# Second layer norm, self-attention, third layer norm and router in one stage, with a region of 4096 rows for each expert

**Trace summary.** The page is one execution under the profiler, slowest core; times in us unless marked ns, Lnnn a source line. Parts: engine busy times, 40 slices in busy tenths (PEclk is TensorE's granted clock), DMA queues, the critical chain, the costliest instruction groups (busy, mean ns, idle before and its releaser), DMA issues. The chain is left out here.

```text
span 3558.0 us, 94637 instructions
## 1 busy us (share of the span) xinstructions
PE 3208.0 (90%) x37447; PEld 2531.4 (71%) x37447; DVE 1983.9 (56%) x3752; ACT 1562.7 (44%) x3120; POOL 1203.3 (34%) x1010
## 2 busy tenths in 40 slices
PE   8669999999999994699997528999999999999996
PEld 6547777777777773577776517777888788787885
DVE  5135454545454546445545204777777777777775
ACT  3235454454454442343441114555555555555542
POOL 1012222222222221212112352555554554555543
PEclk9789999999999996899996559999999999999997
DMA  4551211212121215422212253444434444444531
GB/s 154 194 189 58 60 57 55 63 54 59 55 62 53 65 42 226 194 72 85 83 48 89 102 214 100 157 152 157 163 130 156 141 155 149 158 150 159 164 105 47
DMA packets 263252, 407.02 MB, mean 114 GB/s; under 512 B 85859, under 2 KB 151524, under 8 KB 248422
## 3 DMA queue, kind: packets, MB, share of 16 engines
q1 hardware_dynamic: 226982, 288.95, 25.3%
q10 hardware_dynamic: 18752, 63.25, 4.6%
q0 software_dynamic: 17280, 51.41, 3.9%
HBM read 288.48 MB, written 121.32 MB: 115 GB/s over the span
## 5 line engine op out<-in xcount | busy, mean ns | idle before, releaser
L1877 PE MATMUL e_bank_k<-e_xt,e_w 128*128 128x512 f32 x1824 | 498.4, 411 | 2.4 <-ACT e_kt L2148 2.4
L1797 POOL TENSOR_TENSOR e_w<-e_raw,e_w 128x1024 fp32r<-128x1024 f32 x152 | 366.6, 2436 | 156.5 <-ACT e_w L2117 156.1
L627 PE MATMUL c_bank_k<-c_cth,c_wk 128*128 128x512 f32 x1536 | 416.0, 412 | 0.8 <-DVE c_vend L920 0.8
L627 PE MATMUL c_bank_k<-c_wv,c_cth 128*128 128x512 f32 x1536 | 413.8, 410 | 0.0
L1877 PEld LDWEIGHTS e_bank_k<-e_xt,e_w 128*128 128x128 f32 x1824 | 324.8, 190 | 75.8 <-issue 9.4
L788 ACT ACTIVATE c_probs<-c_bank_s,c_negmax 128x257 f32<-128x257 f32 x512 | 237.1, 474 | 287.7 <-DVE c_negmax L874 240.3
L868 DVE COPY c_v<-c_bank_k 128x512 f32<-128x512 f32 x256 | 177.0, 691 | 292.5 <-PE c_bank_k L627 290.6
L627 PEld LDWEIGHTS c_bank_k<-c_cth,c_wk 128*128 128x128 f32 x1536 | 271.7, 190 | 82.7 <-issue 26.4
L627 PEld LDWEIGHTS c_bank_k<-c_wv,c_cth 128*128 128x128 f32 x1536 | 269.5, 188 | 80.2 <-issue 26.0
L2175 ACT ACTIVATE e_ex<-e_ex 128x512 f32<-128x512 f32 x304 | 189.9, 630 | 249.6 <-DVE e_ex L2352 248.9
L1877 PE MATMUL e_bank_k<-e_w,e_oth 128*128 128x512 f32 x912 | 244.5, 411 | 7.2 <-POOL e_oth L1824 7.2
(11 more groups left out here) (242 smaller groups left out, 5931.4 us busy)
## 6 DMA issues: line engine op xcount, KB each, us to landing
e_raw<-w SPq DMA_DIRECT2D x76, 1024.0 KB, 6.3
e_vw<-values_scratch SPq DMA_DIRECT2D x152, 256.0 KB, 4.0
c_ct<-ctx_t SPq DMA_DIRECT2D x128, 256.0 KB, 3.2
rows_scratch<-c_pad ACTq DMA_DIRECT2D x4, 5168.0 KB, 21.3
e_xr<-rows_scratch SPq DMA_DIRECT2D x19, 1024.0 KB, 5.4
values_scratch<-e_vs SPq DMA_DIRECT2D x76, 256.0 KB, 2.0
xn_scratch<-n_xt ACTq DMA_DIRECT2D x16, 1024.0 KB, 5.9
a_xn<-xn_scratch ACTq DMA_DIRECT2D x16, 1024.0 KB, 6.8
```

What stands on the lines that cost most here:

```text
L627: last = nc.tensor.matmul(bank_k[k][:], lhs, rhs, start=(c == 0 and q == 0), stop=(c == CC - 1 and q == 2))
L1797: nc.gpsimd.tensor_tensor(w[m][1][:, c], raw[RAW[m]][:, c], w[m][0][:, c].bitcast(F32), ALU.subtract).then_inc(s_w_split, 1)
L1877: last = nc.tensor.matmul(bank_k[bank][:], lhs, rhs, start=(c == 0 and q == 0), stop=(c == C - 1 and q == 2))
```

**Timings so far.**

| what | value |
|---|---|
| median of 3 runs | 3556.13 us (3551.16 to 3560.32) |
| the profiled execution: own time, span | 3559.76 us, 3558.0 us |
| TensorE matmul busy | 3208.0 us, 90% |
| VectorE busy | 1983.9 us, 56% |
| ScalarE busy | 1562.7 us, 44% |
| GpSimd busy | 1203.3 us, 34% |
| mean granted TensorE clock | 0.938 |

**Computes.**

```python
x = x + cross_attention(layernorm(x), ctx)      # 16 heads of 32
x = x + self_attention(layernorm(x))            # 16 heads of 32, within a sequence of 32 rows
h = layernorm(x)
probs = softmax(h @ router_w + router_b)        # 4 experts
_, top2 = top_k(probs, 2)
for e in range(4):                              # each expert is an attention with weights of its own
    member = (top2 == e).any(-1)
    w_tok = where(member, probs[..., e], 0)
    out += scatter_by_order(w_tok * attention_e(rows of h with member, within their sequence))
x = x + out
```

**Change tried.**

`norm_phase` "n1", `attention_phase` and `route_phase` are replaced by one stage, `self_phase`. In supertile `s` it does the self-attention of `s`, the layer norm and transposes of supertile `s + 2`, the third layer norm of the rows of `s`, and the logits, ranks and indirect stores of supertile `s - 1`. `xn_scratch` goes; the rows of the second layer norm stay on the chip. Keys are no longer laid out in blocks with zeros between (`kb`): the scores take four times as many matmuls of a quarter of the contraction, in two halves with a wait between, and both score banks serve one tile. The two score banks also take the transposes, the logits and the ranks in turn.

Ranks need the number of earlier rows of each expert. With a region of 4096 rows for each expert they are known supertile by supertile (`run`), and `rows_scratch` has 17,984 rows. `moe_phase` reads the first row of each supertile from a table.

```diff
+REGIONS = EXPERTS * TOK + (EXPERTS - 1) * N + 2 * HALO
...
             for k in range(4):
-                lo = k * (COMP // 4)
-                for a, b in ((lo, lo + 2432), (lo + 2432, lo + COMP // 4)):
+                lo = k * (REGIONS // 4)
+                for a, b in ((lo, lo + 4480), (lo + 4480, lo + REGIONS // 4)):
                     rows = min(P, b - a)
                     act.dma_start(comp_d[a:b].rearrange("(k p) c -> p k c", p=rows),
                                   bc_mid(pad[0:rows], (b - a) // rows)).then_inc(s_pad_out, 16)
...
-                    pe.wait_ge(s_s_free[t % 2], (SUP // 2) * i + t // 2 + 1)
-                    for g in range(C):
-                        for q in range(TILE_SEQ):
-                            last = nc.tensor.matmul(
-                                bank_s[t % 2][LQ * q:LQ * q + LQ, g * P:(g + 1) * P],
-                                qt[:, g, t * P + LQ * q:t * P + LQ * q + LQ], kb[:, g, t * TILE_SEQ + q, :, :],
-                                start=True, stop=True, skip_group_check=True)
+                    due(pe, s_shift, i)
+                    for odd in range(2):
+                        if odd:
+                            pe.wait_ge(s_scores_half, i + 1)
+                        for g in range(C):
+                            for q in range(TILE_SEQ):
+                                at = slice(t * P + LQ * q, t * P + LQ * q + LQ)
+                                for k in range(2):
+                                    r = 2 * odd + k
+                                    head = slice(DH * r, DH * r + DH)
+                                    col = odd * P + g * LQ
+                                    last = nc.tensor.matmul(bank_s[k][LQ * q:LQ * q + LQ, col:col + LQ],
+                                                            qt[head, g, at], kt[head, g, at],
+                                                            start=True, stop=True, skip_group_check=True)
+                        last.then_inc(s_scores if odd else s_scores_half, 1)
...
+                for t in range(SUP):          # TensorE, supertile s, with m = s - 1
+                    values(t)
+                    scores(t)
                 queries(0)
                 sums(0)
                 queries(1)
+                turn_routed(m, 0)
                 sums(1)
                 queries(2)
+                turn_routed(m, 1)
+                logits(m, 0)
                 project(0)
+                turn_routed(m, 2)
+                logits(m, 1)
                 sums(2)
                 queries(3)
+                turn_routed(m, 3)
+                logits(m, 2)
                 project(1)
+                turn_rows(s + 2, 0)
+                logits(m, 3)
                 sums(3)
                 keys(0)
+                turn_rows(s + 2, 1)
                 project(2)
+                turn_rows(s + 2, 2)
                 keys(1)
+                turn_rows(s + 2, 3)
                 project(3)
+                ranks(m)
                 keys(2)
                 keys(3)
...
+            def scatter(s):               # GpSimd
+                pool.wait_ge(s_place, 2 * s + 2)
+                pool.wait_ge(s_weight, s + 1)
+                pool.wait_ge(s_row, SUP * s + SUP)
+                pool.wait_ge(s_meta, 10 + 3 * s + 3)
+                for t in range(SUP):
+                    for k in range(2):
+                        nc.gpsimd.indirect_dma_start(comp_d, bass.IndirectOffsetOnAxis(ap=place[:, k, t:t + 1], axis=0),
+                                                     rows[s % 2][:, t, :], None).then_inc(s_put, 16)
...
+                output_lo(s, 3)
+                row(s, 1)
+                row(s, 2)
+                if s:
+                    scatter(s - 1)
+                row(s, 3)
+            scatter(LAST)
...
             def load_rows(n):             # moe_phase
-                sp.dma_start(xr[:], comp_d[bass.ds(n * N + HALO, N), 0:D].rearrange("(t p) d -> p t d", p=P))\
+                sp.dma_start(xr[:], comp_d[bass.ds(first_row(n) + HALO, N), 0:D].rearrange("(t p) d -> p t d", p=P))\
                     .then_inc(s_xr_in, 16)
...
-    norm_phase(nc, "n1", x1_d, xn_d)
-    attention_phase(nc, "a", 1, SELF_SCALE, w[2:6].rearrange("(l m) p c n -> l m p c n", m=4), bias_p[1:2],
-                    bias_o[1:2].unsqueeze(1), xn_d, x1_d, out_t)
-    route_phase(nc, out_t, r_w, r_b.broadcast_to([P, EXPERTS]), comp_d, table_d, expert_d)
+    self_phase(nc, SELF_SCALE, w[2:6], bias_p[1], bias_o[1:2], x1_d, out_t, r_w, r_b.broadcast_to([P, EXPERTS]),
+               comp_d, table_d, expert_d)
```

More of the change, by code:

```diff
@@ L949, in _, with self_phase, use, place_in @@
             residual(TILES - 1)
-def attention_phase(nc, tag, layers, scale, w_d, bias_d, bo_d, xn_d, x_d, y_d, routed=None):
+def self_phase(nc, scale, w_d, bias_d, bo_d, x_d, y_d, rw_d, rb_d, comp_d, tab_d, exp_d):
+    Q, K, V, O = range(4)
+    LAST = SUPERS - 1
+    VALUES, QUERIES, PROJECT, KEYS = range(2, 6)
+    HI, LO = 9, 16
+    BIG = 65536.0
+    SE = SUP * EXPERTS
+    CONSTS = 20
+    def use(s, what):
+        return 4 * s + (VALUES + 1 if s == LAST and what == PROJECT else what)
+    spot = {}
+    spots = [0, 0]
+    sides = []
+    def place_in(bank, key):
+        spot[key] = (bank, spots[bank])
+        spots[bank] += 1
+    for n in range(2):
+        for t in range(SUP):
+            place_in(0, ("rows", n, t))
+    for s in range(SUPERS + 1):
+        sides.append(tuple(spots))
+        if s:
+            for t in range(SUP):
+                place_in(0, ("routed", s - 1, t))
+            place_in(1, ("logits", s - 1))
+            place_in(1, ("ranks", s - 1))
+        if s + 2 < SUPERS:
+            for t in range(SUP):
+                place_in(0, ("rows", s + 2, t))
+    place_in(1, ("counts",))
@@ L970, in attention_phase @@
[L970 to L978, removed]
@@ L1030, in use @@
-        def use(i, what, final=False):
-            return 4 * i + (VALUES + 1 if final and what == PROJECT else what)
-        block = ctx.enter_context(nc.Block())
[L1036 to L1054, removed]
+        w = [[sb(f"a_w{m}_{k}", [P, C, D], F32R) for k in range(2)] for m in range(4)]
@@ new lines, in self_phase @@
+        bias_qk = sb("a_bias_qk", [P, 2, C])
+        bias_v = sb("a_bias_v", [P, C])
+        bias_q = sb("a_bias_q", [P, C])
+        bo = sb("a_bo", [P, D])
+        xi = sb("a_xi", [P, SUP, D])
+        xn = [[sb(f"a_xn{b}_{k}", [P, C, N], F32R) for k in range(2)] for b in range(2)]
+        qt = sb("a_qt", [P, C, N])
+        kt = sb("a_kt", [P, C, N])
+        v = sb("a_v", [P, SUP, D])
+        ex = [sb(f"a_ex{b}", [P, H, LQ]) for b in range(2)]
+        negmax = [sb(f"a_negmax{b}", [P, H]) for b in range(2)]
@@ new lines, in self_phase @@
+        total = sb("a_total", [P, H])
+        inv = [sb(f"a_inv{b}", [P, H]) for b in range(2)]
+        pt = [sb(f"a_pt{b}", [P, H, P]) for b in range(2)]
+        ot = sb("a_ot", [P, C, P])
+        oth = [[sb(f"a_oth{b}_{k}", [P, C, P], F32R) for k in range(2)] for b in range(2)]
+        x = [sb(f"a_x{b}", [P, D]) for b in range(2)]
+        y = [sb(f"a_y{b}", [P, D]) for b in range(2)]
+        power = sb("a_power", [P, SUP])
+        stats = sb("a_stats", [P, SUP, 6])
+        mv = sb("a_mv", [P, SUP, 2])
@@ new lines, in self_phase @@
+        rstd = sb("a_rstd", [P, SUP])
+        rows = [sb(f"r_rows{b}", [P, SUP, ROW]) for b in range(2)]
+        xt = [sb(f"r_xt{b}", [P, C, P]) for b in range(2)]
+        y_stats = [sb(f"r_stats{b}", [P, 6]) for b in range(2)]
+        y_mv = [sb(f"r_mv{b}", [P, 2]) for b in range(2)]
+        y_rstd = [sb(f"r_rstd{b}", [P, 1]) for b in range(2)]
+        rw = sb("r_rw", [P, C, EXPERTS])
+        rb = sb("r_rb", [P, EXPERTS])
+        ident = sb("r_ident", [P, P])
+        ones = sb("r_ones", [P, P])
@@ new lines, in self_phase @@
+        tied = sb("r_tied", [P, SUP, EXPERTS, EXPERTS])
+        rank = sb("r_rank", [P, SUP, EXPERTS])
+        member = sb("r_member", [P, EXPERTS, SUP])
+        away = sb("r_away", [P, EXPERTS, SUP])
+        before = sb("r_before", [P, EXPERTS, SUP])
+        run = sb("r_run", [P, EXPERTS])
+        pos = sb("r_pos", [P, EXPERTS, SUP])
+        first_pos = sb("r_first_pos", [P, EXPERTS, SUP])
+        last_pos = sb("r_last_pos", [P, EXPERTS, SUP])
+        place_f = sb("r_place_f", [P, 2, SUP])
@@ new lines, in self_phase @@
+        place = sb("r_place", [P, 2, SUP], U32)
+        over = sb("r_over", [P, EXPERTS, SUPERS])
+        used = sb("r_used", [P, EXPERTS])
+        start = sb("r_start", [P, EXPERTS])
+        reached = sb("r_reached", [P, SUPS, EXPERTS - 1])
+        owner = sb("r_owner", [P, SUPS + 2])
+        same = sb("r_same", [P, SUPS + 1])
+        tab = sb("r_tab", [P, SUPS, 8])
+        own_start = sb("r_own_start", [P, SUPS, EXPERTS])
+        first_sup = sb("r_first_sup", [P, SUPS])
+        where = sb("r_where", [P, 2, SUPS])
@@ new lines, in self_phase @@
```

(319 more changed lines are left out.)

795 lines of the change are left out of this document (266 added, 529 removed).

**Effect.** Faster: a run takes 2.3% less time than it did.

The changed kernel takes 3472.98 us (median of 4 runs, 3471.52 to 3477.02) against 3557.47 us before (median of 4). The ratio is 0.9767, 95% interval 0.9750 to 0.9784: 84.5 us less.

What follows compares the result with a forecast made beforehand. The prediction took TensorE to bound the self-attention, with gaps before and behind it that fusing mostly removes: 3556 - 67 - 147 + 110 + 42 = 3494 us, stated as 3490 us, between 3440 and 3545 in 8 cases of 10.

Steps and rivals of the forecast that it cites:

- The tail: Behind the self-attention: last ranks, twice eight stores, VectorE steps, barrier and first load keep 57 us, saving 147.
- The padding: Scratch fill ahead of the first exponentials: rows grow 1.84 times, ScalarE's 47.4 us become some 90, 42 us more.
- The head: Ahead of the self-attention: one load, statistics, GpSimd's normalising and first transposes keep 26 us, saving 67.
- TensorE's added work and waits in the stage: Fused self-attention stage: transposes, logits, scores, ranks and some 15 us of waits for VectorE add 110 us.
- Transposes: Work TensorE takes over in the fused stage: 64 tile transposes at 0.60 us, 38 us.
- Logits: Work TensorE takes over in the fused stage: some 0.9 us a tile at full clock, 30 us.
- Scores: Self-attention scores: 128 records, 1.5 us a tile plus a wait between halves, against 1.08 before, 22 us.
- Ranks: Work TensorE takes over in the fused stage: ranks cost 5 us.
- the 15 allowed: Fused stage: some 15 us of TensorE waits for VectorE, whose queue grows.
- The way to the other side: Fused stage: longer queues hold TensorE 10 us in each of 8 supertiles, about 3575 us; slower by over 0.3%: 0.08.

**Why the prediction was right.**

The kernel became 84.5 us faster, 3557.5 to 3473.0 us, where 3490 us and a gain of some 66 us were forecast. **The main cause of the measured outcome is that layer norm, logits, ranks and stores now run beside a self-attention that TensorE sets. This takes 204.4 us out of two stretches in which TensorE waited (93.5 to 36.2 us ahead of the self-attention, 204.1 to 57.0 us behind it) and puts 75.8 us of mostly TensorE work into the stage; 44 us of the balance are lost again to a larger padding, whose issue blocks ScalarE.** With the logits done twice the stage grew by 25.9 us and TensorE's work in it by 26.7 us, so TensorE sets it. With the 48 stores inside the stage moved behind the last ranks, to the other 16, and into a scratch that the experts do not read, the stretch behind the self-attention grew from 57.0 to 117.7 us, while the stage shrank by only 3.8 us. With the larger padding alone the kernel before took 45.1 us more. The 57 us saved ahead of the self-attention, and what was saved behind it beside the stores, are read from the two traces; no run takes them apart.

Step by step:

- **The tail, from the last output product of the self-attention to the experts' first work, forecast to keep 57 us of 204 and save 147.** Measured 57.0 us, a saving of 147.1. Its parts were those named: two groups of eight stores on GpSimd, one before and one behind the last tile's row, small VectorE steps, barrier and first load. Only the stores had a price of their own, 20 us; that the whole agrees so closely is luck in part. Lines of the changed kernel's timeline:

```profile
1979.18 0.96 POOL L1231 DMA_INDIRECT rows_scratch<-r_rows,r_place  x1 [0.30 <-issue]
1983.70 2.08 POOL L1221 TENSOR_SCALAR r_rows<-a_y,r_mv,r_rstd 128x512 f32<-128x512 f32 x1
1985.84 1.12 PE L1339 MATMUL a_bank_s<-r_ident,r_rows 128*128 128x128 f32 x4 [10.15 <-POOL r_rows L1221]
1997.02 1.10 POOL L1231 DMA_INDIRECT rows_scratch<-r_rows,r_place  x1 [11.24 <-DVE r_place L1706]
2006.07 0.96 POOL L1231 DMA_INDIRECT rows_scratch<-r_rows,r_place  x1 [0.30 <-issue]
2022.89 1.08 PE L2287 MATMUL e_bank_t<-e_ident,e_xr 128*128 128x128 f32 x4 [26.69 <-DMA e_xr<-rows_scratch]
```

  Of the 147.1 us, 60.7 are the 48 stores. Most of the other 86 is TensorE's: before, the transposes and logits of a tile, for 32 tiles in a row, were spaced by 2.45 us in a stretch with a granted clock of 0.51 (1.2 GHz); 28 of these tiles, 69 us at that spacing, now lie in the stage, at 0.98, for some 1.3 us each. Two lines of the kernel before, the transposes of one tile and of the next (its logits run between them):

```profile
1923.33 1.09 PE L2749 MATMUL r_turned<-r_ident,r_rows 128*128 128x128 f32 x4
1925.78 1.09 PE L2749 MATMUL r_turned<-r_ident,r_rows 128*128 128x128 f32 x4
```

- **The padding, forecast at 42 us more on the path by the ratio of the rows, 1.84.** (47.4 us at that ratio are 87, which the forecast rounded up to 90.) Measured 44.0 us in the changed kernel and 45.1 us alone; TensorE's wait behind it grew from 45.7 to 90.6 us. The eight issues take 94.8 us for 39.1 MB, 413 GB/s, where the DMA engines moved 400 GB/s from 176.6 to 249.9 us: about the pace of the transfer itself. With the same rows issued in 64 small DMAs between the work of the cross-attention, each 0.32 to 0.54 us of the queue, the wait fell to 2.6 us and the kernel took 3383.2 us, 89.8 us less; about half of that is the wait that the kernel before had already. The Trainium skill, page "DMA: Bandwidth & Descriptors", section "Issuing engines are not separate DMA queues", calls the time on the sequencer to initiate a DMA "usually small relative to the DMA itself"; here the large ones, 9,520 KB each, took up to 23.8 us to issue against 32.1 us to land, so the measurement decides, and the sentence holds only for the small ones, 612 KB at 0.32 to 0.39 us against 4.4 us to land.
- **The head, from the last product of the cross-attention to the first query product, forecast to keep 26 us of 93.5 and save 67.** Measured 36.2 us, a saving of 57.3; this term was mis-sized by 10 us. The load of the first rows, issued within 2 us of four weight loads, took 13.3 us from issue to first use. GpSimd normalises a tile in 2.07 us (8.26 us for four), where VectorE took 0.54 us for that in the stage it replaces; and the four transposes share one bank, the last three waiting 1.56 us each until the tile before is read:

```profile
1408.18 0.38 SPq L1130 DMA_DIRECT2D a_xi<-x_scratch  x1
1421.53 2.47 DVE L1635 BATCH_NORM_STATS2 a_stats<-a_xi 128x6 f32<-128x512 f32 x4 [16.58 <-DMA a_xi<-x_scratch]
1424.37 2.14 POOL L1180 TENSOR_SCALAR a_rstd<-a_mv 128x4 f32<-128x4 f32 x1 [15.48 <-DVE a_mv L1638]
1427.73 8.26 POOL L1185 TENSOR_SCALAR a_xi<-a_xi,a_mv,a_rstd 128x512 f32<-128x512 f32 x4
1437.91 1.09 PE L1327 MATMUL a_bank_s<-r_ident,a_xi 128*128 128x128 f32 x4 [1.56 <-DVEq L1649]
1440.41 4.81 PE L1310 MATMUL a_bank_p<-a_xn,a_w 128*128 128x512 f32 x11 [1.41 <-DVE a_xn L1646]
```

- **TensorE's added work and waits in the stage, forecast at 110 us.** Measured 75.8 us; this term was mis-sized by 34 us, and it is the largest miss. Transposes were priced by the length of their piece, 0.60 us for each of 64 tiles, 38 us. They are spaced by some 0.42 us (0.36 ahead of a product, 0.43 ahead of logits), and 56 tiles lie inside the stage: 23.5 us. Logits: 28 tiles at 0.85, 23.8 us against 30. Scores: 1.50 us a tile against 1.01 us of the same spacing before, 32 tiles, 15.7 us against 22. Ranks: 7 at 0.36, 2.5 us against 5. TensorE's idle time rose from 9.5 to 14.5 us, 5 us against the 15 allowed. The sum is 70.5 us. The busy time of the large products, the same in number, rose by another 4.2 us, from 387.3 to 391.5; why is open. Two lines of the changed kernel for the 0.36, and two of the kernel before for the 1.01:

```profile
1646.24 0.60 PE L1327 MATMUL a_bank_s<-r_ident,a_xi 128*128 128x128 f32 x4
1646.60 3.06 PE L1310 MATMUL a_bank_p<-a_w,a_oth 128*128 128x512 f32 x12
1659.56 1.08 PE L1197 MATMUL a_bank_s<-a_kb,a_qt 128*32 128x128 f32 x32
1660.57 3.07 PE L1174 MATMUL a_bank_p<-a_xn,a_w 128*128 128x512 f32 x12
```

- **The way to the other side, a TensorE held back by VectorE's and GpSimd's queues through the one pair of score banks, 10 us in each supertile.** It did not happen: TensorE is busy 511.0 of 525.5 us, and all its waits at the scores (L1400) there are 3.8 us. The waits in the stage that concern the scores (us in total, times, longest us):

```profile
PE a_bank_s L1400 <- PE a_bank_s L1400: 2.1, 5, 0.6
PE a_bank_s L1400 <- DVE a_ex L1720: 1.2, 1, 1.2
PE a_bank_s L1400 <- issue: 0.5, 2, 0.3
```

The misses have opposite signs, +10 and -34 us, and with the padding's +2 and the -2 of the experts' stage they make up the 21 us by which the sum of the forecast, 3494 us, was above the measurement, to within 3 us. The mechanisms forecast are the ones measured; that the total came so near is in part two misses that cancel.

**What to carry to other kernels.**

Work that leaves TensorE idle was nearly free here inside a stage that TensorE sets, and cost its full time outside: the same 48 indirect stores were worth about 4 us in one place and 61 us in the other. When a change enlarges a DMA, look at what stands behind its issue in that engine's queue; a large DMA can hold the issuing engine for about as long as it moves bytes, and cutting it into pieces between other work gave back 90 us here, more than the whole change had gained. Price TensorE work by the spacing from one piece to the next, not by the length of the piece.

**What the runs showed of the hardware that was not expected.**

ScalarE's queue was held for up to 23.8 us by a DMA of 9,520 KB, for up to 12.7 us by one of 5,168 KB in the kernel before, and for 0.32 to 0.39 us by ones of 288 rows (612 KB). Six issues in a row (three large, three of 34 KB) took 73.3 us, 24.4 us for each pair. Where between 612 and 5,168 KB the queue begins to hold the engine was not measured.

In the head, a GpSimd operation on 128x4 elements took 2.14 us, where seven others of that form and line in the stage took 0.2 us. It ran while VectorE did a 128x2048 subtraction of two inputs from 1424.20 to 1426.46 us, and ended with it at 1426.51 us. The Trainium skill, page "GPSIMD Engine Reference", section "Specifications", says that GpSimd shares its SBUF interfaces with VectorE and contends with VectorE instructions that have two SBUF inputs; this piece of the trace agrees. So does another: GpSimd's normalising of four tiles from 1450.37 us took 10.29 us, where it took 8.26 us in the head, and a VectorE subtraction of the same form ran for 2.29 us of it. No run took the overlap away.
